# One matmul of zeros at the head of each score step in a gated cross-attention and mixture-of-experts layer

## The chip, the cores and the metric

One Trainium2 chip, all 8 cores. Each core computes 2 of the 16 batch elements with every weight and without any exchange with the others. The metric is the device time in microseconds of the slowest core. TensorE appears as PE in the profile (its weight loads as PEld), VectorE as DVE, ScalarE as ACT, GpSimd as POOL, and SyncE, which starts most DMAs, as SP.

## The reference

```python
# 16 batch elements, 256 tokens, width 256; 16 heads of 16
def attention(q, k, v, wq, wk, wv, wo):
    xq, xk, xv = heads(q @ wq.T), heads(k @ wk.T), heads(v @ wv.T)
    scores = einsum('bhqd,bhkd->bhqk', xq, xk) / sqrt(16)
    scores = where(causal, scores, -inf)
    return merge(softmax(scores) @ xv) @ wo.T

def ffn(h, wi, bi, wo, bo, lora_A, lora_B, gate_w, gate_b):
    # 8 experts that share wi and wo and differ by a rank-16 term; two experts for each token
    scores = softmax(h @ gate_w.T + gate_b); top_v, top_i = top_k(scores, 2)
    for e in range(8):
        gate = (top_i == e).sum(-1) * top_v.sum(-1)
        inter = h @ wi.T + bi + (h @ lora_A[e].T) @ lora_B[e].T
        out = out + gate * (relu(inter) @ wo.T + bo)

x = x + tanh(g_xattn) * attention(layernorm(x), ctx, ctx, ...)
x = x + tanh(g_ffn) * ffn(layernorm(x), ...)
```

## The kernel before

Every engine has its own program, and all of them walk through one hand-written list, `STEPS`. An engine does its share of each step and passes over steps that aren't its own, so the order within an engine is fixed by the list, and between engines only semaphores hold the order. A step is named by a kind, the batch element `b` (0 or 1 on each core) and more indices. What a step writes in PSUM is a fill of one of 8 banks of 512 columns. `wait_free(pe, fill)` makes TensorE wait until the fill before it in that bank has been read; `full` and `taken` are the two semaphores of a bank.

Products are made three times over, with each operand split into a high and a low part. The projections `k`, `q` and `v` come first, with all 128 rows of the array. The low and high parts of q and k are then copied by DMA into `q_stack` and `k_stack`, where each head has its 16 dimensions three times, 48 rows. Heads 0 to 7 lie from row 0, heads 8 to 15 from row 64.

Then come the score steps, 24 on each core: 12 `S` and 12 `ST`, six of each for each batch element. Group `i` (0 or 1) stands for two quads of heads, one from row 0 and one from row 64, and `part` (0, 1, 2) for a third of the work; a step fills two banks, one for each quad.

- `S` (L524, L528) makes scores with queries on the partitions: 4 or 8 matmuls of 48 rows, and a causal mask added by one bf16 matmul of 128 rows for each bank (L528). VectorE then takes each row's maximum (L889, two reductions of 512 columns for each step).
- `mT` (L535) transposes the maxima of a group, ScalarE copies them to `max_row` (L643), and SP sends them by DMA into an extra row of `q_stack` (L368, `stack_max`).
- `ST` (L550) makes the scores transposed and with the maximum subtracted: 49 rows, the extra one included. Its part 0 waits for the DMA of the group's maxima. ScalarE takes the exponential of each bank (L693), GpSimd zeroes what the mask hides (L982).
- `AV` (L568) multiplies the probabilities by the values, 128 rows by 32 columns of the array; two `AV` steps make 32 matmuls. `raw` copies the result, `oT` (L579) and `nT` (L585) transpose it around a normalisation, `wo` (L425) is the output projection, `ln2` the second layer norm on VectorE, and `x2T` (L499) the transposes with which the feed-forward layer begins.

The order around the change: after the projections the list holds a step `("warm", 0, 2)` of two matmuls of zeros; then the six `S` steps of element 0; then `S` of element 1 and `ST` of element 0 in turn, the `AV` steps of element 0 from the middle of that; then `ST` of element 1 among `AV`, `oT`, `nT` and `wo` of element 0. A second `("warm", 1, 2)` follows the last `ST`. The matmuls of zeros are made by `keep_warm` (L419): 128 rows, 512 columns, bf16. Eleven of them (`WARM_UP`) open the program.

On SP's queue the order is: stacking of element 0, `wi`, stacking of element 1 (its last is `q_stack` from the low part), `bT`, `stack_max(0, 0)`, `stack_max(0, 1)`, `w2T` (1 MB), two small loads and `bi`, `stack_max(1, 0)`, two more loads, `stack_max(1, 1)`, the output.

Of the kernel before, what the change touches and what calls it, by code (L numbers as in the profile page):

```python
# [172 lines left out]
def flamingo_layer(nc, x, ctxT, g_xattn, g_ffn, wqT, wkT, wvT, woT, wiT, bi, w2T, bo, abT, bT, gate_b, out):  # L173
    with ExitStack() as ctx:
        def sb(name, shape, dt):
            return ctx.enter_context(nc.sbuf_tensor(name, shape, dt))
# [66 lines left out]
        both = sb("both", [P, T, EXPERTS], F32)  # L243
# [30 lines left out]
        def nth(step):  # L274

            b, n = FILL_AT[fill_of(step)]
            return b, n + 1

        def ps_of(step):
            return bank[nth(step)[0]]  # L280
# [9 lines left out]
        def wait_free(eng, step):  # L290

            b, n = nth(step)
            if n > 1:
                eng.wait_ge(taken[b], n - 1)
# [118 lines left out]
        def _(pe):  # L413
            mm = nc.tensor.matmul

            def keep_warm(dst, n):

                for _ in range(n):
                    mm(dst[:], zeros[:, 0:P], zeros[:], start=True, stop=True)  # L419
# [59 lines left out]
            def step(s):  # L479
# [26 lines left out]
                elif kind == "S":  # L506
                    _, _, i, part = s
                    both = [("S", b, i + GROUPS * m, part) for m in range(DK)]
                    for fill in both:
                        wait_free(pe, fill)  # L510
                    if i == 0 and part == 0:
                        if b == 0:
                            pe.wait_ge(others_stacked, 16 * 2 * SPLITS)
                            pe.wait_ge(stacked[b][0], 16 * 2 * SPLITS)
                        else:
                            for m in range(DK):
                                pe.wait_ge(stacked[b][m], 16 * 2 * SPLITS)
# [18 lines left out]
                elif kind == "ST":  # L536
                    _, _, i, part = s
                    both = [("ST", b, i + GROUPS * m, part) for m in range(DK)]
                    for fill in both:
                        wait_free(pe, fill)  # L540
                    if part == 0:
                        pe.wait_ge(ones_stacked, 16 * NB * DK)
                        pe.wait_ge(max_stacked[b][i], 16 * DK)
# [93 lines left out]
            for s in STEPS:  # L637
                step(s)
# [418 lines left out]
```

## Time and profile before

| what | us |
|---|---|
| median of 2 runs | 130.07 (129.48 to 130.66) |
| the profiled execution, device time | 129.7 |
| its span on the slowest core, core 7 | 127.9 |
| spans of all cores | 122.7 to 127.9 |
| busy on core 7: PE, DVE, ACT, POOL | 101.1, 73.4, 47.1, 44.1 |

The span runs from a core's first instruction to its last; the device time of the same execution is 1.8 us above the longest span. The cores do the same work on different data and end up to 5.2 us apart. PEclk is the share of TensorE's full clock that was granted in a stretch: 0.50 is 1.2 GHz, 1.00 is 2.4 GHz, and a value between them means that the stretch had some of each. A matmul's duration in the rows has its way through the array in it; what one adds to a row of matmuls is the distance between starts.

### The profile page before, as it was taken

The numbers are of one execution on the slowest core, as the hardware profiler recorded it, in microseconds if no ns is written. First come the engines' busy times: TensorE is split into PE (matmuls) and PEld (weight loads), VectorE is DVE, ScalarE is ACT, GpSimd is POOL, SyncE is SP. The second block draws the span as 40 slices with busy tenths as digits, with TensorE's granted clock in tenths as the row PEclk, the third lists the DMA queues.
The fourth block names the chain that finished last, engine by engine and source line by source line (L and its number), as shares of the span: only waits on it lengthen the run. The fifth ranks groups of instructions, "written<-read, shape, count | busy, mean of one in ns | idle before, by whom it ended". The sixth has DMA issues, their size and how long they took to land.

```text
span 127.9 us, 2093 instructions; the slowest of 8 cores (122.7 to 127.9 us)
## 1 busy us (share of the span) xinstructions
PE 101.1 (79%) x767; PEld 80.9 (63%) x767; DVE 73.4 (57%) x193; ACT 47.1 (37%) x93; POOL 44.1 (34%) x57
## 2 busy tenths in 40 slices
PE   6829872995640799971979977997999999999991
PEld 2227861953210466541566843895999999999980
DVE  1629998149650255270004287499589899964462
ACT  4132751153000084462362953411548220266500
POOL 7043595008600026923223218910006612015500
PEclk9985999599655555698555599999999999999999
DMA  3785789999999103911000000000000000002002
GB/s 85 176 278 171 115 137 131 162 326 108 121 141 180 65 0 76 220 45 44 3 0 0 8 0 0 0 5 0 0 0 0 5 0 0 3 5 82 0 0 82
DMA packets 8298, 8.87 MB, mean 69 GB/s; under 512 B 1344, under 2 KB 7712, under 8 KB 8288
## 3 DMA queue, kind: packets, MB, share of 16 engines
q1 hardware_dynamic: 8000, 7.95, 31.0%
q0 software_dynamic: 288, 0.79, 4.1%
q8 instruction: 6, 0.10, 0.4%
q14 instruction: 4, 0.03, 0.1%
HBM read 5.00 MB, written 0.52 MB: 43 GB/s over the span
## 4 chain that ended last, share of the span: by engine, by line
PE 52%; DMA 20%; DVE 15%; ACT 4%; SPq 4%; issue 2%; POOL 1%; DVEq 0%
PE bank L425 24%; DMA q_stack<-a_lo 10%; PE bank L445 9%; PE bank L550 6%; DMA q_stack<-max_row 5%; DMA cin<-in_ctxT 5%; PE bank L568 5%; DVE xn L779 3%; SPq L348 3%; PE bank L528 2%; PE bank L524 2%; ACT early L693 2%; PE bank L579 1%; DVE key L802 1%; PE bank L499 1%
## 5 line engine op out<-in xcount | busy, mean ns | idle before, releaser
L889 DVE TENSOR_REDUCE neg_max<-bank 128x2 f32<-128x512 f32 (+1 forms) x24 | 15.3, 685 | 16.0 <-PE bank L528 16.0
L982 POOL TENSOR_SCALAR_AFFINE_SELECT early<-early 128x256 f32<-128x256 f32 (+1 forms) x24 | 11.4, 485 | 31.3 <-ACT early L693 30.7
L693 ACT ACTIVATE early<-bank 128x512 f32<-128x512 f32 x24 | 13.0, 594 | 20.2 <-PE bank L550 20.0
L717 ACT ACTIVATE late<-bank,bi_sb 128x256 f32<-128x256 f32 x32 | 12.9, 476 | 17.8 <-PE bank L425 17.1
L987 POOL TENSOR_TENSOR h_lo<-late,h_hi 128x512 fp32r<-128x512 f32 x7 | 9.5, 1353 | 28.6 <-DVE h_hi L934 28.6
L524 PE MATMUL bank<-k_stack,q_stack 48*128 48x128 f32 (+1 forms) x64 | 8.5, 374 | 9.1 <-DMA q_stack<-a_lo 5.9
L524 PEld LDWEIGHTS bank<-k_stack,q_stack 48*128 48x128 f32 x64 | 6.4, 251 | 12.1 <-issue 10.3
L550 PE MATMUL bank<-q_stack,k_stack 49*128 49x256 f32 (+1 forms) x64 | 9.3, 404 | 4.1 <-DMA q_stack<-max_row 2.4
L550 PEld LDWEIGHTS bank<-q_stack,k_stack 49*128 49x128 f32 x64 | 6.6, 265 | 8.5 <-issue 8.5
L425 PE MATMUL bank<-a_hi,wb_hi 128*128 128x256 f32 x32 | 9.2, 286 | 0.3 <-DVE a_lo L924 0.3
L445 PE MATMUL bank<-w_hi,h_hi 128*128 128x256 f32 x32 | 9.3, 289 | 0.1
L425 PE MATMUL bank<-xT_hi,wi_hi 128*128 128x256 f32 x32 | 9.2, 286 | 0.0
L445 PE MATMUL bank<-w_lo,h_hi 128*128 128x256 f32 x32 | 9.0, 282 | 0.0
L445 PE MATMUL bank<-w_hi,h_lo 128*128 128x256 f32 x32 | 9.0, 282 | 0.0
L425 PE MATMUL bank<-a_hi,wb_lo 128*128 128x256 f32 x32 | 9.0, 282 | 0.0
L425 PE MATMUL bank<-a_lo,wb_hi 128*128 128x256 f32 x32 | 9.0, 281 | 0.0
L425 PE MATMUL bank<-xT_hi,wi_lo 128*128 128x256 f32 x32 | 9.0, 281 | 0.0
L425 PE MATMUL bank<-xT_lo,wi_hi 128*128 128x256 f32 x32 | 9.0, 281 | 0.0
L930 DVE TENSOR_TENSOR late<-late 128x512 f32<-128x512 f32 x8 | 6.0, 752 | 5.2 <-ACT late L717 3.9
L568 PE MATMUL bank<-early,v_ones 128*32 128x128 f32 (+1 forms) x128 | 8.0, 399 | 0.8 <-POOL early L982 0.8
L972 POOL TENSOR_TENSOR wi_lo<-late,wi_hi 128x1024 fp32r<-128x1024 f32 x2 | 4.7, 2354 | 8.5 <-ACT wi_hi L643 8.5
L528 PE MATMUL bank<-causal,ident_b 128*128 128x256 bf16 (+1 forms) x24 | 7.3, 396 | 0.0
(150 smaller groups left out, 245.5 us busy)
## 6 DMA issues: line engine op xcount, KB each, us to landing
late<-in_wiT SPq DMA_DIRECT2D x2, 512.0 KB, 10.7
late<-in_w2T SPq DMA_DIRECT2D x1, 1024.0 KB, 7.2
xin<-in_x SPq DMA_DIRECT2D x2, 256.0 KB, 5.0
cin<-in_ctxT SPq DMA_DIRECT2D x2, 256.0 KB, 6.8
k_stack<-a_hi SPq DMA_DIRECT2D x4, 128.0 KB, 11.9
q_stack<-a_hi SPq DMA_DIRECT2D x4, 128.0 KB, 12.6
late<-in_bT SPq DMA_DIRECT2D x1, 512.0 KB, 13.2
out<-late SPq DMA_DIRECT2D x4, 128.0 KB, 1.7
```

The costliest lines, as they stand in the source:

```text
L425: last = mm(dst, lhs[a](i), rhs[b](i), start=first, stop=True, skip_group_check=True)
L445: last = mm(dst, a[:, slot, t * P:(t + 1) * P], w2[w][:, c, :], start=(c == 0 and k == 0 and t < banks), stop=True, skip_group_check=True)
L524: mm(ps_of(both[m])[:, n * width:(n + 1) * width], q_stack[b][rows, 4 * i + j, q0:q0 + P], k_stack[b][rows, 4 * i + j, 0:width], start=(n ...
L528: mm(edge, ident_b[:], causal[:].to_broadcast([P, len(heads), P]), start=False, stop=True, skip_group_check=True).then_inc(full[nth(fill)[ ...
L550: last = mm(ps_of(both[m])[:, n * width:(n + 1) * width], k_stack[b][rows, 4 * i + j, k0:k0 + P], q_stack[b][rows, 4 * i + j, SEQ - width: ...
L568: last = mm(ps[HSLOT * j:HSLOT * (j + 1), c0 + kt * P:c0 + SEQ], v_ones[:, v0:v0 + HSLOT], src, start=(kt == 0), stop=(kt == 1), skip_grou ...
L693: nc.scalar.activation(probs[:, u % PSLOTS, part, :], ps_of(fill)[:], ACT.Exp, scale=SCALE).then_inc(taken[nth(fill)[0]], 1)
L717: last = nc.scalar.activation(dst[:, i, :], ps[:, i * SEQ:(i + 1) * SEQ], ACT.Relu, bias=bi_sb[:, c:c + 1])
L889: v.tensor_reduce(neg_max[:, b, i, m, h0:h0 + n, min(part, 1)], ps_of(fill)[:].rearrange("p (n w) -> p n w", w=width), AX.X, ALU.max, nega ...
L930: v.tensor_tensor(hidden[:, n % HSLOTS], relu1[:, n % 2], relu2[:, n % 2], ALU.add).then_inc(hidden_ready, 1)
L982: p_.affine_select(out=blk, in_=blk, pattern=[[0, n], [1, P]], compare_op=ALU.is_ge, fill=0.0, base=0, channel_multiplier=-1).then_inc(mas ...
L987: p_.tensor_tensor(h_lo[:, slots_of(n), :], hidden[:, n % HSLOTS], h_hi[:, slots_of(n), :], ALU.subtract).then_inc(h_ready, 1)
```

## The change

Each `S` step and each `ST` step gets one `keep_warm` matmul of zeros into the first of its two banks, after the waits for free banks, ahead of any other wait of the step, and ahead of its score matmuls, whose first one overwrites what the zeros left.

```diff
@@ step "S"
                     for fill in both:
                         wait_free(pe, fill)
+                    keep_warm(ps_of(both[0]), 1)
                     if i == 0 and part == 0:
                         if b == 0:
                             pe.wait_ge(others_stacked, 16 * 2 * SPLITS)
@@ step "ST"
                     for fill in both:
                         wait_free(pe, fill)
+                    keep_warm(ps_of(both[0]), 1)
                     if part == 0:
                         pe.wait_ge(ones_stacked, 16 * NB * DK)
                         pe.wait_ge(max_stacked[b][i], 16 * DK)
```

That is 24 matmuls of 512 columns more on each core, on TensorE alone; no other engine's program changes.

## Rows read from the trace of the kernel before

**Rows 1.** Two cores' spans and mean granted clocks, shortest and longest.
```profile
core 1: 122.7 us, clock 0.875
...
core 7: 127.9 us, clock 0.840
```
**Rows 2.** Busy time by stretch, core 7: busy us (instructions), granted clock, DMA, GB/s.
```profile
44.00:52.00 8.00, 8.00 (x46) 4.95 (x44) 5.11 (x8) 4.30 (x9) 3.60 (x7) 0.50 0.24 59
...
64.00:71.00 7.00, 6.02 (x33) 4.27 (x30) 1.63 (x5) 3.63 (x8) 2.03 (x4) 0.50 0.00 0
```
**Rows 3.** The same view of core 1.
```profile
44.00:52.00 8.00, 8.00 (x52) 4.90 (x54) 4.40 (x7) 5.17 (x10) 4.46 (x7) 0.50 0.33 98
...
64.00:71.00 7.00, 5.48 (x63) 3.81 (x61) 4.34 (x14) 5.16 (x9) 2.12 (x4) 1.00 0.01 4
```
**Rows 4.** TensorE in order, core 7: start, us, what, count, idle before.
```profile
42.40 1.12 PE L524 MATMUL bank<-k_stack,q_stack 48*128 48x128 f32 x8 [5.93 <-DMA q_stack<-a_lo]
...
52.11 2.03 PE L568 MATMUL bank<-early,v_ones 128*32 128x256 f32 x32
54.08 0.50 PE L524 MATMUL bank<-k_stack,q_stack 48*128 48x256 f32 x4
...
55.67 0.50 PE L524 MATMUL bank<-k_stack,q_stack 48*128 48x256 f32 x4 [0.33 <-DVE neg_max L889]
...
57.86 0.27 PE L535 MATMUL bank<-ident,neg_max 128*16 128x128 f32 x1 [0.77 <-DVE neg_max L889]
60.54 0.79 PE L550 MATMUL bank<-q_stack,k_stack 49*128 49x256 f32 x4 [2.41 <-DMA q_stack<-max_row]
61.27 2.79 PE L568 MATMUL bank<-early,v_ones 128*32 128x256 f32 x32
...
73.67 1.51 PE L568 MATMUL bank<-early,v_ones 128*32 128x256 f32 x32
```
**Rows 5.** The chain that ended last, core 7: start, us, what.
```profile
53.84 6.57 DMA q_stack<-max_row
```
**Rows 6.** TensorE in order, core 1: the transposes `oT` and `x2T`.
```profile
63.59 1.09 PE L579 MATMUL bank<-ident,cin 128*128 128x128 f32 x8
...
74.09 0.66 PE L499 MATMUL bank<-ident,xn 128*128 128x128 f32 x4
```
**Rows 7.** The same view of core 0.
```profile
43.54 1.11 PE L524 MATMUL bank<-k_stack,q_stack 48*128 48x128 f32 x8 [4.61 <-DMA q_stack<-a_lo]
...
59.65 0.50 PE L550 MATMUL bank<-q_stack,k_stack 49*128 49x256 f32 x4
...
77.12 1.12 PE L499 MATMUL bank<-ident,xn 128*128 128x128 f32 x4
```
**Rows 8.** The same view of core 4.
```profile
41.12 1.11 PE L524 MATMUL bank<-k_stack,q_stack 48*128 48x128 f32 x8 [3.57 <-DMA q_stack<-a_lo]
...
57.27 0.50 PE L550 MATMUL bank<-q_stack,k_stack 49*128 49x256 f32 x4
...
61.10 1.09 PE L579 MATMUL bank<-ident,cin 128*128 128x128 f32 x8
```
**Rows 9.** Matmuls of zeros, core 7: ns least/median/most, first and last.
```profile
L419 PE MATMUL bank<-zeros x15: 379/634/634, 1.3 to 77.3; 128*128 128x512 bf16 x15
```
**Rows 10.** TensorE in order: two zeros on core 1 (half), core 7 (full).
```profile
25.54 1.08 PE L419 MATMUL bank<-zeros 128*128 128x512 bf16 x2
...
26.33 0.61 PE L419 MATMUL bank<-zeros 128*128 128x512 bf16 x2
```
**Rows 11.** TensorE in order, core 7: element 0's `S`, full clock.
```profile
27.03 0.66 PE L524 MATMUL bank<-k_stack,q_stack 48*128 48x128 f32 x8
...
28.16 0.51 PE L524 MATMUL bank<-k_stack,q_stack 48*128 48x256 f32 x4
...
28.92 0.51 PE L524 MATMUL bank<-k_stack,q_stack 48*128 48x256 f32 x4
```
**Rows 12.** Busy time by stretch, core 4, as in Rows 2.
```profile
64.00:69.00 5.00, 4.95 (x36) 3.93 (x40) 2.20 (x5) 3.48 (x5) 0.82 (x2) 0.50 0.02 5
```

## The prediction

> **What bounds the kernel now.** I read the cores first [rows 1]. They do the same work, and the longest span, 127.9 us on core 7, has nearly the lowest mean clock, so the question is where a core loses its clock. Next I read the busy time by stretch [rows 2, 3]. From 44 to 52, where `S` of element 1 and `ST` of element 0 take turns, TensorE is busy 8.00 of 8.00 us on both cores and still has 0.50 (1.2 GHz); on the other six cores the same. From 64 to 71 core 7 stays at 0.50 and core 1 has 1.00. Then TensorE's instructions in order, to split each core's time in four:
>
> - up to the landing of `q_stack`, 42.40 on core 7, TensorE having waited 5.93 us [rows 4];
> - stretch B from there to the first `ST` of element 1: 18.14 us on core 7 (42.40 to 60.54), 16.11 on core 0 [rows 7];
> - stretch C from there to `x2T`. The span less the last part puts `x2T` at 79.3 on core 7, so C is 18.75; on core 0 it is 17.47 (59.65 to 77.12);
> - the rest, 48.6 us on core 1 (122.7 less 74.09) [rows 1, 6]. No core sits more than 0.2 us from it, and all of it has the full clock.
>
> In B TensorE is the bound: its score matmuls come one behind the other, VectorE is busy 5.11 of the 8 us and ScalarE 4.30 [rows 2]. Core 7 has one wait more there, 2.41 us for the DMA of the maxima, 6.57 us on the way [rows 4, 5]; SP's queue has the 1 MB of `w2T` ahead of it. In C the chain goes through TensorE, except for ScalarE's exponential between two `ST` steps and VectorE's layer norm.
>
> **What one matmul of zeros costs.** A single one takes 0.379 us at the full clock and 0.634 at half [rows 9], two 0.61 and 1.08 [rows 10]. So each adds 0.23 us at full and 0.45 at half.
>
> **Element 0's `S` steps and the first of element 1: seven, taken at nothing.** The six of element 0 lengthen a stage that ends in the wait for `q_stack`, and the first of element 1 stands ahead of that wait. At half clock they are 7 x 0.45 = 3.15 us, and the wait is 5.93 on core 7, 4.61 on core 0 and 3.57 on core 4 [rows 4, 7, 8]. The stacking DMAs were issued before and don't move. The cover is thinnest on core 4; without any the price would be the 3.15.
>
> **Seven in the first part of B, 42.40 to 52.11.** Nothing hides these. At half clock 9.71 us becomes 9.71 + 3.15 = 12.86. At full clock the same work is two `S` steps of part 0 at 1.13 (27.03 to 28.16) and two others at 0.76 (28.16 to 28.92) [rows 11], three `ST` steps at 0.50 [rows 8], one of eight matmuls at 0.66, as the eight in rows 11, and two `mT` at 0.27 [rows 4]: 6.5, with 7 x 0.23 = 1.6 on top 8.1. VectorE needs some 1.3 us for each `S` step, and an `S` and an `ST` with their zeros take 1.7, so TensorE stays the bound.
>
> What does the clock do here? The rows show that being busy doesn't bring it back: score matmuls use 48 rows of the array, the mask 128. It comes back on core 7 between 52 and 54, in the first `AV` burst, of 128 rows. The zeros are 128 rows by 128 columns, and they more than double the work of that kind in these steps. I take it that they bring the clock back after some 4.5 us of the 12.86, my choice between at once and not before `AV`: 4.5 + 8.36 x 8.1/12.86 = 9.8, which is what it takes now. Ends: 8.1 and 12.86.
>
> The Trainium skill, TensorE: Matmul & The Clock Gate, "What's actually happening", says that the clock is set by how busy TensorE has been, and that activity releases it. Read as busy time, matmuls added to a stretch that is busy throughout could change nothing but its length; the trace speaks against that reading, since 8.00 us of 8.00 had 0.50. By it the sum would be that of the third rival.
>
> **`AV` and the four after it.** The first `AV` burst takes 2.0 us on core 7, and 1.51 at the full clock [rows 4]. From 54.08 to `mT` at 57.86 and its end at 58.13 it is 4.05 us at full. Of the four zeros there, the two of `ST` steps lie in the waits of 0.33 and 0.77 for VectorE [rows 4], the two of `S` steps add 0.46: 4.5. The zeros ahead of the first `ST` of element 1 stand before its wait for the maxima and add 0.23 where there is no wait.
>
> B is then 9.8 + 1.5 + 4.5 + 0.2 = 16.0. On core 0: 43.54 + 16.0 = 59.6, as now. On core 7: 58.4, but the DMA of the maxima lands at 60.4. Its issue follows `mT` and `w2T`, which move little, so I keep 60.54: the wait takes over what TensorE gains there.
>
> **C.** Core 7 loses the clock again after 54 to 60, which hold little but score matmuls and waits: the next `AV`, from 61.27, takes 2.79 instead of 1.51 [rows 4]. With four zeros more in that stretch I expect the clock to hold. C at the full clock all along: core 4 from the first `ST` to `oT`, 57.27 to 61.10 = 3.83 [rows 8], and core 1 from `oT` to `x2T`, 63.59 to 74.09 = 10.50 [rows 6]: 14.3, against 18.75 on core 7. Five zeros lie on the path (the two `ST` steps ahead of `oT`, each behind a bank that ScalarE frees; the one ahead of `wo`; the last two, ahead of the exponential on which the last `AV` waits): 1.15. The sum is 15.5. At half clock the first three are 0.45 each, and the five 1.8.
>
> **The sum.** Core 7: 60.54 + 15.5 + 48.6 = 124.6; core 0: 59.6 + 15.5 + 48.6 = 123.7. The profiled execution took 129.7 for its span of 127.9, 1.8 more, and lies 0.4 under the median of 130.07. 124.6 + 1.8 = 126.4; I say 126.5, 2.7% under the median. A measurement here tells 2% from no change, some 2.6 us.
>
> **Rival 1: the clock holds in C but comes back in B only with `AV`,** on at least one late core. On core 0 the first part is 12.86, `AV` at half 2.0, then 4.5 and 0.2: 43.54 + 19.6 = 63.1, and 63.1 + 15.5 + 48.6 = 127.2, so 129.0: no difference. For it: one core of eight is enough. Against it: half of B's new work is of the kind that brought the clock back elsewhere.
>
> **Rival 2: the transposes drop the clock in C.** Core 4 had the full clock when `oT` began at 61.10 and 0.50 from 64 to 69, while core 1 kept it through the same work [rows 8, 12, 3]. If only the transposes decide, C on core 0 is its 17.47 with 2 x 0.23 ahead of `oT`, 0.45 ahead of `wo`, 0.46 at the end: 18.8. 59.6 + 18.8 + 48.6 = 127.0, so 128.8; with rival 1 on the same core, 3.6 later, 132.4. Against it: the `ST` zeros stand close on both sides of the transposes.
>
> The Trainium skill, TensorE: Matmul & The Clock Gate, "Part 4: PE-mode transpose", says that transposes don't count as busy for the clock in the way matmuls do. By that rule this rival holds wherever the transposes fill the time; core 4's rows agree, core 1's don't.
>
> **Rival 3, slower: the zeros cost and bring nothing.** If the clock takes no notice of them, every core keeps its pattern and pays. Core 7: 42.40 + 12.86 + 2.0 + 4.5 + 0.2 = 62.0 (its DMA wait gone, swallowed), C 18.75 + 1.8 = 20.55, and 48.6: 131.1, so 132.9, slower by 2.2%. It decides from the point where B's 3.15 exceed the 2.41 of that wait. For it: the mask matmuls of 128 rows are there already and don't bring the clock back. Against it: only these.
>
> **How the numbers follow.** Forecast 0.42, own range 125.0 to 127.6; rival 1 0.24; rival 2 0.13; rival 3 0.16; 0.05 for better than forecast (the clock back at once in B and the maxima landing earlier: 1.7 less, 124.8). Faster by over 2% (under 127.47) takes nearly all of the forecast and the 0.05: 0.44. Within 2%: rival 1, two thirds of rival 2, the rest of the forecast: 0.36. Slower: rival 3 and the bad end of rival 2: 0.20. The range goes from 124.8 to 132.0 and leaves out rival 3 and the worst of rival 2.
>
> **What would show it.** In the changed kernel's clock by stretch: 1.00 somewhere between 46 and 52 on most cores (B right), 1.00 from 55 to 75 on all (C right). `AV` bursts of 1.51 on core 7 instead of 2.03 and 2.79. The wait for `q_stack` shorter but there. The forecast is wrong if 44 to 52 still has 0.50 on the last core (rival 1), if the clock falls at `oT` (rival 2), or if both bursts stay long (rival 3).

## The result and the profile after

The changed kernel took 131.5 us in the median of 43 runs, the kernel before 129.63 in 42 runs beside it: a ratio of 1.018, 95% interval 1.0153 to 1.0207. It is slower by 1.8%, where 2.7% faster was forecast. (Ratios here compare undisturbed executions alone, medians take in all of them, so where the two differ the ratio is the one to read.) The profiled execution took 130.97 us, with a span of 129.2 on core 2.

First the cores of the changed kernel, which answer to [rows 1]. The mean clock is up on seven of eight cores, and yet five spans, the longest among them, are longer.

```profile
core 1: 128.5 us, clock 0.841
core 2: 129.2 us, clock 0.894
...
core 7: 127.8 us, clock 0.853
```

Then the busy time by stretch on core 2 (busy us and instructions by engine, granted clock, DMA share, GB/s), which answers to [rows 2].

```profile
44.00:56.00 12.00, 12.00 (x56) 6.04 (x54) 4.35 (x7) 4.46 (x8) 3.58 (x7) 0.50 0.29 68
60.00:64.00 4.00, 3.33 (x25) 1.72 (x25) 2.58 (x4) 2.04 (x4) 1.10 (x3) 1.00 0.25 35
64.00:72.00 8.00, 6.50 (x70) 4.09 (x70) 1.62 (x5) 5.09 (x12) 3.78 (x8) 1.00 0.01 2
72.00:77.00 5.00, 4.23 (x56) 2.90 (x55) 3.66 (x15) 4.24 (x6) 1.47 (x4) 1.00 0.02 5
77.00:81.00 4.00, 3.15 (x30) 1.65 (x27) 1.12 (x4) 1.08 (x2) 3.15 (x4) 0.71 0.00 0
```

Two things are to be seen. Until the first `AV` the clock is 0.50 with TensorE busy all the time, longer than before. After it the clock is 1.00 up to 77; the same holds on all eight cores from 60 to 72, where core 7 had 0.50 before. On four of the eight (0, 2, 3 and 7) it then falls for 3 to 4 us shortly ahead of `x2T`, as core 2 shows from 77 to 81. Last come TensorE's instructions in order on core 2, for the lengths; `S` is now L525, the mask L529, `ST` L552, `AV` L570.

```profile
43.66 1.12 PE L525 MATMUL bank<-k_stack,q_stack 48*128 48x128 f32 x8 [3.64 <-DMA q_stack<-a_lo]
...
45.54 0.63 PE L419 MATMUL bank<-zeros 128*128 128x512 bf16 x1
46.10 0.80 PE L552 MATMUL bank<-q_stack,k_stack 49*128 49x256 f32 x4
46.83 0.61 PE L419 MATMUL bank<-zeros 128*128 128x512 bf16 x1
47.37 0.79 PE L525 MATMUL bank<-k_stack,q_stack 48*128 48x256 f32 x4
...
57.30 1.92 PE L570 MATMUL bank<-early,v_ones 128*32 128x256 f32 x32
...
64.09 0.50 PE L552 MATMUL bank<-q_stack,k_stack 49*128 49x256 f32 x4
64.53 1.51 PE L570 MATMUL bank<-early,v_ones 128*32 128x256 f32 x32
...
80.20 1.12 PE L499 MATMUL bank<-ident,xn 128*128 128x128 f32 x4
```

Against core 7 of before [rows 4], the slowest of each kernel:

| stretch | before, core 7 | after, core 2 |
|---|---|---|
| landing of `q_stack` | 42.40 | 43.66 |
| to the first `AV` | 9.71 | 13.64 |
| to the first `ST` of element 1 | 8.43, with 2.41 of waiting | 6.79 |
| C, to `x2T` | 18.75 | 16.11 |
| to the end | 48.6 | 49.0 |

The stretch to the first `AV` is 13.64 on every core of the changed kernel, and 9.70 or 9.71 on every core of the kernel before. C is 15.43 to 16.11 on all eight, where it was 15.64 to 19.14. So the change gains up to 3.7 us in C and pays 3.93 ahead of it.

### The profile page after: what moved, and what is told of

It reads as the page before. It is cut to its first block, busy times and chain, and to the rows that moved or that the text cites. A ratio compares the mean times of both kernels' runs of the same rounds, so it can differ in the third digit from the quotient of the medians.

```text
span 129.2 us, 2141 instructions; the slowest of 8 cores (122.6 to 129.2 us)
## 1 busy us (share of the span) xinstructions
PE 107.1 (83%) x791; PEld 80.5 (62%) x791; DVE 72.7 (56%) x193; ACT 47.3 (37%) x93; POOL 44.2 (34%) x57
## 3 DMA queue, kind: packets, MB, share of 16 engines
q1 hardware_dynamic: 8000, 7.95, 32.1%
## 4 chain that ended last, share of the span: by engine, by line
PE 62%; DMA 16%; DVE 10%; ACT 4%; SPq 4%; issue 2%; POOL 0%; DVEq 0%
PE bank L425 27%; DMA q_stack<-a_lo 11%; PE bank L445 9%; PE bank L570 6%; PE bank L552 5%; DMA cin<-in_ctxT 5%; PE bank L419 5%; PE bank L525 3%; SPq L348 3%; PE bank L529 3%; DVE xn L781 2%; PE bank L499 2%; ACT early L695 1%; DVE att L899 1%; DVE neg_max L891 1%
## 5 line engine op out<-in xcount | busy, mean ns | idle before, releaser
L419 PE MATMUL bank<-zeros 128*128 128x512 bf16 x39 | 17.4, 511 | 5.9 <-DVE neg_max L891 3.0
L525 PE MATMUL bank<-k_stack,q_stack 48*128 48x128 f32 (+1 forms) x64 | 8.8, 384 | 5.9 <-DMA q_stack<-a_lo 3.6
L525 PEld LDWEIGHTS bank<-k_stack,q_stack 48*128 48x128 f32 x64 | 6.2, 250 | 10.5 <-DMA q_stack<-a_lo 4.1
L419 PEld LDWEIGHTS bank<-zeros 128*128 128x128 bf16 x39 | 4.3, 117 | 12.8 <-issue 9.4
L552 PEld LDWEIGHTS bank<-q_stack,k_stack 49*128 49x128 f32 x64 | 5.5, 225 | 5.0 <-issue 5.0
L570 PE MATMUL bank<-early,v_ones 128*32 128x128 f32 (+1 forms) x128 | 7.7, 383 | 0.8 <-POOL early L984 0.8
## 6 DMA issues: line engine op xcount, KB each, us to landing
late<-in_wiT SPq DMA_DIRECT2D x2, 512.0 KB, 11.2
k_stack<-a_hi SPq DMA_DIRECT2D x4, 128.0 KB, 13.4
q_stack<-a_hi SPq DMA_DIRECT2D x4, 128.0 KB, 14.6
out<-late SPq DMA_DIRECT2D x4, 128.0 KB, 1.8
```

Source lines behind the costliest of these rows:

```text
L525: mm(ps_of(both[m])[:, n * width:(n + 1) * width], q_stack[b][rows, 4 * i + j, q0:q0 + P], k_stack[b][rows, 4 * i + j, 0:width], start=(n ...
L552: last = mm(ps_of(both[m])[:, n * width:(n + 1) * width], k_stack[b][rows, 4 * i + j, k0:k0 + P], q_stack[b][rows, 4 * i + j, SEQ - width: ...
L570: last = mm(ps[HSLOT * j:HSLOT * (j + 1), c0 + kt * P:c0 + SEQ], v_ones[:, v0:v0 + HSLOT], src, start=(kt == 0), stop=(kt == 1), skip_grou ...
```

## The experiments

Theory A, formed on these two traces: matmuls of zeros count as work for the clock; where it has just come back, one in each step holds it; among score matmuls at half clock, one in each step doesn't bring it back and only costs. Theory B: the clock held in C for another reason, as everything there came later and closer together. Theory C: matmuls of zeros don't count, those of data would. "The first seven", "the seven" and "the last ten" are the 24 zeros in order: up to the wait for `q_stack`, from there to the first `AV`, and the rest. Each diff is against the changed kernel.

**The last ten alone.**

```diff
 # S
-                    keep_warm(ps_of(both[0]), 1)
+                    if (b, i) == (1, 1) and part > 0:
+                        keep_warm(ps_of(both[0]), 1)
 # ST
-                    keep_warm(ps_of(both[0]), 1)
+                    if (b, i) >= (0, 1) and (b, i, part) != (0, 1, 0):
+                        keep_warm(ps_of(both[0]), 1)
```

> Keeps only the last ten zeros: those of the two S and two ST steps around the first AV burst and of the six ST steps of element 1. Theory A (the zeros count as work for the clock, and the early ones only cost): the part from the landing of q_stack to the first AV is 9.7 us again, the clock holds from the first AV to x2T on every core, stretch C is 15.4 to 16.1 us as in the changed kernel, and the time is about 126.5, some 2.5% under the kernel before. Theory B (the zeros don't touch the clock; it held in the changed kernel because everything there came some 4 us later and closer together): the clock falls again near 58 and at the transposes on several cores, C is 17 to 19 us plus about 1, and the time is about 131.

Measured: 127.79 us against 130.47, ratio 0.9889 (0.9825 to 0.9953): faster, by some 1%. On every core 9.70 or 9.71 us to the first `AV`, and C 15.43 to 15.46 on seven cores, 15.89 on core 7. The gain is smaller than expected: B's second part (`AV` to the first `ST` of element 1) took 7.1 to 8.3 us, against 6.4 to 7.1 on the seven cores of the kernel before that have no wait in it, and on the slowest core, core 2, where it took 8.29, `q_stack` landed only at 44.09. Core 0 by stretch, the columns as above:

```profile
44.00:52.00 8.00, 8.00 (x47) 4.75 (x45) 4.28 (x7) 4.21 (x8) 2.77 (x6) 0.50 0.16 3
58.00:72.00 14.00, 11.45 (x131) 7.61 (x131) 5.38 (x14) 9.70 (x18) 5.76 (x12) 1.00 0.02 5
```

**The seven alone.**

```diff
 # S
-                    keep_warm(ps_of(both[0]), 1)
+                    if b == 1 and (i, part) in ((0, 1), (0, 2), (1, 0)):
+                        keep_warm(ps_of(both[0]), 1)
 # ST
-                    keep_warm(ps_of(both[0]), 1)
+                    if b == 0 and (i, part) in ((0, 0), (0, 1), (0, 2), (1, 0)):
+                        keep_warm(ps_of(both[0]), 1)
```

> Keeps only the seven zeros between the landing of q_stack and the first AV. Theory A: that part is 13.6 us at 0.50 as in the changed kernel, the clock is lost again in C on most cores as before the change, and the time is about 133, some 3% over the kernel before. Theory B: the part is 13.6 us and C keeps the clock as in the changed kernel, some 14.5 us, so the time is about 130.

Measured: 132.09 us in the profiled execution and 134.95 in the median of four runs, against 130.47; there is no interval. 13.63 or 13.64 us to the first `AV`, and the clock is lost again on every core, between 61 and 69, about the head of C or within it; C is 15.66 to 18.97. Core 1 by stretch:

```profile
44.00:52.00 8.00, 8.00 (x40) 4.41 (x40) 2.58 (x4) 4.12 (x8) 2.85 (x7) 0.50 0.41 129
58.00:72.00 14.00, 11.55 (x93) 7.87 (x93) 4.65 (x10) 8.73 (x17) 5.69 (x12) 0.74 0.05 10
72.00:80.00 8.00, 6.31 (x67) 3.59 (x66) 4.10 (x16) 3.65 (x6) 2.79 (x5) 0.71 0.00 0
```

The start of C is as late here as in the changed kernel (61.2 to 64.0), so lateness alone doesn't hold the clock; and with the last ten alone the clock held though C started at 58.1 to 62.1, near the 57.3 to 60.5 of the kernel before. Theory B falls. The last ten hold the clock, and the seven cost.

**Data in place of zeros.** The tile is overwritten by x rounded to bf16, ahead of the first warm step; the two semaphores' other lines are left out here.

```diff
 # VectorE, at the first warm step; TensorE waits for noise_set there
+                    dve.wait_ge(opened, 1)
+                    v.tensor_copy(zeros[:], xin[:, 0:2, :].rearrange("p t d -> p (t d)")).then_inc(noise_set, 1)
```

> All 24, but with x rounded to bf16 in place of the zeros (from the two warm matmuls after the projections on). Theory A with zeros as good as data: the same as the changed kernel within 1%, 0.50 from the landing of q_stack to the first AV. Theory C (a matmul of zeros does not count as work for the clock, one of data would): the clock comes back within that part, it takes 9 to 11 us instead of 13.6, and the time is about 128.

Measured: 131.59 us, ratio 1.0187 (0.9989 to 1.0384), as the changed kernel. 13.64 or 13.65 us to the first `AV` on all eight cores. Theory C falls. The Trainium skill, TensorE: Matmul & The Clock Gate, "Seeing it yourself", advises to ablate with random data, because zero operands don't trip a limiter of current that it describes; in the records here only 0.50 and 1.00 occur as levels, and zeros and data come out alike. Core 2:

```profile
44.00:56.00 12.00, 12.00 (x52) 5.82 (x50) 5.16 (x8) 4.46 (x8) 4.45 (x7) 0.50 0.31 88
```

**Fourteen zeros in the wait for `q_stack`,** none elsewhere.

```diff
 # S
-                    keep_warm(ps_of(both[0]), 1)
+                    if (b, i, part) == (1, 0, 0):
+                        keep_warm(ps_of(both[0]), 14)
 # ST
-                    keep_warm(ps_of(both[0]), 1)
```

> None of the 24, but 14 zeros in a row in the wait for q_stack, ahead of the first S of element 1. Theory A: the clock comes back during these 14 and the part up to the first AV takes about 6.6 us instead of 9.7, less where the row outlasts the wait; C keeps its old pattern; about 127. Theory C (zeros do not count): 0.50 throughout, the row takes 14 x 0.43 = 6.0 us against a wait of 3.6 to 5.9, so that the start is 0 to 2.4 us later; about 131.

Measured: 129.61 us against 130.47, ratio 1.0066 (1.0017 to 1.0114): no faster. The zeros bring the clock back on all eight cores, and the first `AV` comes 7.1 to 8.2 us after the start instead of 9.7. But on seven cores it falls again in the score matmuls that follow, before the first `AV`, C keeps its old losses (up to 19.1 us), and on six cores the row outlasts the wait, so the gain is gone. Only core 7 kept the clock from the row to `x2T`: 7.12 us to the first `AV`, and 14.34 in C, with no zeros in either. Core 0:

```profile
40.00:44.00 4.00, 3.78 (x11) 1.40 (x11) 0.01 (x1) 0.00 (x0) 0.00 (x0) 0.54 0.00 0
44.00:49.00 5.00, 4.54 (x35) 2.37 (x33) 2.66 (x5) 2.62 (x6) 0.81 (x2) 1.00 0.00 0
49.00:56.00 7.00, 6.58 (x65) 3.77 (x65) 3.27 (x6) 3.63 (x9) 5.08 (x7) 0.76 0.56 151
```

**Two zeros in each of the seven steps,** with the last ten; none in the first seven steps.

```diff
 # S
-                    keep_warm(ps_of(both[0]), 1)
+                    if b == 1 and (i, part) != (0, 0):
+                        keep_warm(ps_of(both[0]), 2 if (i, part) in ((0, 1), (0, 2), (1, 0)) else 1)
 # ST
-                    keep_warm(ps_of(both[0]), 1)
+                    keep_warm(ps_of(both[0]), 2 if b == 0 and (i, part) in ((0, 0), (0, 1), (0, 2), (1, 0)) else 1)
```

> The last ten, and in place of one zero two in each of the seven steps between q_stack's landing and the first AV. If one was merely too few to bring the clock back: it comes back in that part on most cores, and the part takes under 13.6 us in spite of seven zeros more; about 130. If zeros among score matmuls can't bring it back whatever their number: 0.50 throughout, 9.7 + 14 x 0.43 + 7 x 0.14 = 16.7 us, and about 134.5.

Measured: 131.27 us against 130.19 (four runs, no interval). The clock comes back ahead of the first `AV` on all eight cores. On core 4 it shows in the first two rows below: two zeros take 0.85 us, and the `S` matmuls behind them 0.50, where the changed kernel's take 0.79.

```profile
45.60 0.85 PE L419 MATMUL bank<-zeros 128*128 128x512 bf16 x2
46.38 0.50 PE L526 MATMUL bank<-k_stack,q_stack 48*128 48x256 f32 x4
...
53.17 1.51 PE L571 MATMUL bank<-early,v_ones 128*32 128x256 f32 x32
```

The stretch is 11.2 to 13.2 us in spite of seven zeros more, and every `AV` takes 1.51. So zeros among these score matmuls can bring the clock back, as the forecast had it, at twice the dose; but at that dose too the zeros cost more than they bring in this stretch.

**Zeros of 256 columns in the seven steps,** with the last ten. `keep_warm` gets its width; the steps are chosen as in the experiment before, with a width of 256 where that has two zeros.

```diff
 # keep_warm
-                    mm(dst[:], zeros[:, 0:P], zeros[:], start=True, stop=True)
+                    mm(dst[:, 0:cols], zeros[:, 0:P], zeros[:, 0:cols], start=True, stop=True)
```

> The last ten, and in each of the seven steps a zero of 256 columns instead of 512. The seven cost 3.93 us in the changed kernel, 0.56 each, where 512 columns at half clock take 0.43. If the rest of 0.13 is a fixed price of a 128-row matmul between score matmuls that otherwise overlap: 9.71 + 7 x (0.21 + 0.13) = 12.1 us to the first AV. If the price goes with the columns: 9.71 + 7 x 0.28 = 11.7 us.

Measured: 129.85 us against 130.19, ratio 1.0073 (1.0018 to 1.0129). 12.14 or 12.15 us to the first `AV` on all eight cores. That is 9.71 + 7 x 0.35: of a zero's 0.56, half of the 512 columns is 0.21, and some 0.13 doesn't depend on the columns.

The 0.13 is a mean, and the rows show where it falls. First core 7 of the kernel before, then core 0 of this one:

```profile
43.45 1.04 PE L528 MATMUL bank<-causal,ident_b 128*128 128x512 bf16 x2
44.42 0.80 PE L550 MATMUL bank<-q_stack,k_stack 49*128 49x256 f32 x4
45.02 0.72 PE L524 MATMUL bank<-k_stack,q_stack 48*128 48x256 f32 x4
45.67 0.61 PE L528 MATMUL bank<-causal,ident_b 128*128 128x256 bf16 x2
```
```profile
44.10 1.03 PE L530 MATMUL bank<-causal,ident_b 128*128 128x512 bf16 x2
44.93 0.42 PE L419 MATMUL bank<-zeros 128*128 128x256 bf16 x1
45.28 0.80 PE L553 MATMUL bank<-q_stack,k_stack 49*128 49x256 f32 x4
46.01 0.40 PE L419 MATMUL bank<-zeros 128*128 128x256 bf16 x1
46.34 0.80 PE L526 MATMUL bank<-k_stack,q_stack 48*128 48x256 f32 x4
47.06 0.61 PE L530 MATMUL bank<-causal,ident_b 128*128 128x256 bf16 x2
```

From the mask to the `ST` behind it a zero of 256 columns adds 0.21 us (0.97 to 1.18), its columns and no more. From that `ST` to the mask of the next `S` it adds 0.53 (1.25 to 1.78). Four of the seven zeros stand ahead of an `ST`, behind 128-row work, and three between an `ST` and an `S`: 4 x 0.21 + 3 x 0.53 = 2.43, which is all of 12.14 less 9.71. With 512 columns the two prices are 0.42 and 0.74.

**Combining: fourteen in the wait and the last ten.** The edits of the first and fourth experiment together.

> The 14 zeros in the wait for q_stack together with the last ten. If the two gains add (zeros count as work wherever they stand): the start of element 1 up to 2 us late on some cores, 7.5 us to the first AV, the clock held from there to x2T with C at 15.4 to 16, about 125, some 3.5% under the kernel before. If something else ends B once TensorE is faster (the DMA of the maxima, which landed 16 to 18 us after q_stack in the kernel before): the first ST of element 1 waits, and the time stays at 126.5 to 127.5, near that of the last ten alone.

Measured: 128.43 us against 130.19, ratio 0.9845 (0.9631 to 1.0058), inconclusive against the last ten alone. The clock is brought back in the wait, and lost again in the score steps on six of eight cores. Five cores wait 0.2 to 1.6 us for the maxima.

**Fourteen in the wait, the seven and the last ten.** The changed kernel without the zeros of element 0's `S` steps, with 14 for one ahead of the wait; run twice.

```diff
 # S
-                    keep_warm(ps_of(both[0]), 1)
+                    if (b, i, part) == (1, 0, 0):
+                        keep_warm(ps_of(both[0]), 14)
+                    if b == 1 and (i, part) != (0, 0):
+                        keep_warm(ps_of(both[0]), 1)
```

> The 14 zeros in the wait, the seven and the last ten. If zeros among score matmuls hold a clock that is there: 1.00 from q_stack's landing to x2T on nearly all cores, 8.1 to 8.5 us to the first AV by the sum of the prediction for the full clock, AV at 1.5, about 124.5 to 125.5, the same as without the seven or a little better. If they don't: the clock falls near 50 as with the 14 alone and the seven cost 0.23 to 0.56 each; about 127.5.

> The kernel with 14 zeros, the seven and the last ten once more, in more rounds: one execution took 126.2 us with 8.0 us to the first AV on every core. If that holds: 126 to 127, a ratio to the kernel before of 0.97 to 0.98.

Measured: 129.57 in the first four runs (126.17 to 131.65, no interval), and then 127.09 against 130.34, ratio 0.9732 (0.9659 to 0.9806). The first `AV` comes 7.94 to 7.96 us after the start on all sixteen cores of the two profiles. On core 0 of the first:

```profile
38.90 5.56 PE L419 MATMUL bank<-zeros 128*128 128x512 bf16 x14 [0.66 <-DVE neg_max L894]
44.39 0.66 PE L528 MATMUL bank<-k_stack,q_stack 48*128 48x128 f32 x8
...
52.34 1.51 PE L573 MATMUL bank<-early,v_ones 128*32 128x256 f32 x32
```

The seven that cost 3.93 us at half clock hold the clock here, where it fell on most cores without them. How they do it isn't separated: they add 128-row work, and they also fill waits of some 0.2 us that TensorE has there without them. This version is 2.7% under the kernel before, which the changed kernel was 1.8% over. It has losses left: on five of the sixteen cores the first `ST` of element 1 waits 0.6 to 1.7 us for the maxima, and on four of these and one more the clock falls about there and C is 16.8 to 17.0 us instead of 15.4.

**Nine in the wait.** The same with 9 for 14.

```diff
 # S, against the version with fourteen
-                        keep_warm(ps_of(both[0]), 14)
+                        keep_warm(ps_of(both[0]), 9)
```

> Nine zeros in the wait for q_stack instead of 14, with the seven and the last ten. With 14 no wait was left on seven of eight cores, so the row itself was up to 2 us too long. If nine bring the clock back as well: 8.0 us to the first AV on all cores, starts up to 2 us earlier than with 14, about 125. If nine are too few on some cores: these take 11 to 13.6 us to the first AV and set the time, 128 to 130.

Measured: 130.74 us against 130.34, ratio 1.006 (0.9976 to 1.0145). In the profile six cores had the clock, and reached the first `AV` in 8.0 to 8.4 us; core 3 took 13.09 and core 1 13.64, and they set the time: spans of 128.0 and 128.4 against 119.3 to 124.1. On core 1 (below) nine zeros didn't bring the clock back; on core 3 they did, from 40.2 to 43.6, but 2.06 us of the wait were left behind them, and the clock fell soon after the score matmuls began at 42.89.

```profile
42.79 1.12 PE L528 MATMUL bank<-k_stack,q_stack 48*128 48x128 f32 x8 [1.48 <-DMA q_stack<-a_lo]
...
56.43 2.79 PE L573 MATMUL bank<-early,v_ones 128*32 128x256 f32 x32
```

**The last ten without the final two.**

```diff
 # ST, against the last ten alone
-                    if (b, i) >= (0, 1) and (b, i, part) != (0, 1, 0):
+                    if (b, i) >= (0, 1) and (b, i, part) not in ((0, 1, 0), (1, 1, 1), (1, 1, 2)):
                         keep_warm(ps_of(both[0]), 1)
```

> The last ten without the final two, those of the two ST steps ahead of the last AV, next to which two warm matmuls stand already. If these two only cost: C is 0.46 us shorter, 15.0, the clock still held to x2T, the ratio to the kernel before 0.985. If they carry the clock there: it falls near x2T on several cores, C is 15.6 to 16.5, and the ratio 0.99 to 1.0.

Measured: 129.41 us in the profiled execution and 131.04 in the median of six runs, against 130.34; there is no interval, and the time settles nothing. C is 14.86 or 14.87 on all eight cores, 0.57 shorter. Two cores lose the clock at `x2T` (core 2, and core 4 at 75.00), stay at half for some ten us with TensorE busy nearly throughout, and take 4 us longer to the end (52.6 and 52.7 instead of 48.6). Core 4:

```profile
73.00:75.00 2.00, 1.17 (x17) 0.42 (x17) 1.83 (x5) 0.94 (x2) 1.49 (x4) 0.99 0.00 0
75.00:84.00 9.00, 9.00 (x54) 7.83 (x51) 3.77 (x14) 1.68 (x4) 4.32 (x1) 0.50 0.01 2
```

That the last two carry the clock into the feed-forward layer isn't shown by this. With the two in place it fell near `x2T` as well: on four cores of the changed kernel, on one with the last ten alone, and with two zeros in each of the seven steps on core 3, from 75.9 to 86, as long as here. What the two cost is shown, 0.57 us; what decides on the fall, and on how long it lasts, is not.

## Why the prediction was wrong

**The step that failed** is "I take it that they bring the clock back after some 4.5 us of the 12.86". On none of the eight cores did they: the clock was 0.50 up to the first `AV`, and this part took 13.64 us on all cores, where 9.8 was forecast. What the rows of before could not show is a single zero among 48-row matmuls at half clock, and I chose between the ends by the kind of work alone. Two zeros in each step do bring it back, and single ones in the same seven steps hold a clock that is there. So with one zero a step what counts in this stretch is whether the clock is up when it begins: 7.95 us on the sixteen cores on which fourteen zeros had raised it, 13.64 where it was down. Core 3 of the version with nine, up at the start and down 0.7 us later, is the one exception.

**A term mis-sized:** 0.45 us for a zero at half clock. It was 3.93 / 7 = 0.56 in the mean. The 0.45 came from zeros behind zeros [rows 9, 10], and it is near right for the four zeros ahead of an `ST` (0.42). The three between an `ST` and an `S` took 0.74 each: without them the `S` matmuls start 0.60 after those of the `ST`, and with a zero between that closeness is lost, whatever the width of the zero.

**Rival 1 is what happened,** with 127.2 for the span and 129.0 for the time; the profiled execution had 129.2 and 130.97. The 2.0 us between are worked out from core 2: 0.78 of price, 0.61 in C and 0.4 behind it because the clock fell for a while ahead of `x2T` there, 0.2 for a later landing and `AV`.

**What held.** The first seven: every wait for `q_stack` but one was still there, 0.8 to 4.4 us long in place of 3.1 to 5.9. On core 7 none was left, though its score matmuls started at 42.15, no later than before; core 0 ended first because `q_stack` landed there at 36.72. The second part of B, 6.7 in rival 1, was 6.8 to 7.8. Core 7's wait of 2.41 for the maxima is gone, but swallowed by the longer B, as rival 3 had it. C at 15.5 was 15.43 to 16.11, and its terms hold up: the 14.3 without zeros was 14.34 on the one core that kept the clock there without any, and the last two zeros cost 0.57 where 0.46 was put. The end, 48.6, was 48.5 to 49.3; that all of it has the full clock was not so even before, as the `x2T` of 1.12 us on core 0 in [rows 7] shows. Rival 2 did not come: `oT` and `nT` ran at 1.00 on every core. What rival 3 described came with the seven alone, which pay and leave C as it was.

The forecast's core 7 sum failed in another place too: I let the DMA's landing end B there, while B's own length did. And one number came near by luck. At the full clock the part to the first `AV` took 7.95 us, where 8.1 was put as 6.5 of work and 1.6 of zeros. Without zeros it took 7.12, as TensorE waits some 0.2 us several times there for the engines that read its banks and for a DMA, and the seven zeros added only 0.83, partly in these waits.

## What to carry to other kernels

A matmul of zeros that holds a clock and one that is to bring it back are two different purchases: put the first behind a burst that has raised the clock, and the second in a wait, all in a row, where it costs nothing as long as the row ends with the wait: here fourteen outlasted it on most cores, and with nine two cores came to the score steps without the clock or lost it at once. Price an inserted matmul at the seam it breaks as well as by its columns: at half clock here 0.42 us behind 128-row work, and 0.74 between an `ST` and an `S`, which follow closely without it. On eight cores the slowest decides, so a measure that worked on six of them brought nothing (nine zeros, ratio 1.006).

## What the runs showed that was not expected

The clock was 0.50 with TensorE busy 12.00 of 12.00 us, zeros included, and wasn't released until `AV`. Zeros and data were alike for the clock. One zero a step was enough to hold it through eight us of score steps (7.95 us on sixteen cores), and not to raise it. And on three cores the clock stayed at half for some ten us at the head of the feed-forward layer, when it was lost just ahead of it, with TensorE busy nearly all the time. The rows of that stretch are short ones in part, matmuls of 8 columns and transposes, and it stays open whether that is the reason.
